# Sliding-window attention plus a quantized gated FFN on eight cores: the 128x128 transposes moved from the DMA queues to TensorE, with another order of the first loads

**Trace summary.** One profiled execution on the slowest core, in us unless ns is written; L12 is line 12 of the kernel. 1 busy time (PEld: TensorE's weight loads), 2 busy tenths in 40 slices (PEclk: granted clock), 3 DMA queues, 4 the chain that ended last, 5 costly groups with the idle time before them and its releaser, 6 DMA issues.

```text
span 2762.8 us, 31586 instructions; the slowest of 8 cores (2729.0 to 2762.8 us)
## 1 busy us (share of the span) xinstructions
PE 2516.2 (91%) x12032; PEld 1181.5 (43%) x12032; DVE 866.3 (31%) x1480; ACT 910.1 (33%) x787; POOL 143.1 (5%) x272
## 2 busy tenths in 40 slices
PE   1988997889789888899999999999999999999998
PEld 0433443445345444444444444444444444444443
DVE  4732254555456555432222222212111110011011
ACT  2533222222122222345555555301333333233331
POOL 0000000000000000000000000000000000000000
PEclk9997898999899999999999999999999999999999
DMA  9996657656765775955555555666444446476571
GB/s 202 249 201 159 162 128 117 148 122 163 129 141 108 171 145 126 188 128 90 116 100 110 107 94 95 131 127 167 77 77 76 77 77 137 76 168 124 121 168 46
DMA packets 446323, 355.47 MB, mean 129 GB/s; under 512 B 357472, under 2 KB 390240, under 8 KB 441440
## 3 DMA queue, kind: packets, MB, share of 16 engines
q0 software_dynamic: 37568, 163.60, 31.1%
q1 hardware_dynamic: 405152, 164.69, 28.3%
q10 hardware_dynamic: 3456, 25.17, 3.4%
HBM read 345.01 MB, written 54.53 MB: 145 GB/s over the span
## 4 chain that ended last, share of the span: by engine, by line
PE 71%; DMA 10%; DVE 6%; issue 6%; ACT 4%; SPq 2%; DVEq 0%; ACTq 0%
PE pa L325 13%; PE pa L334 12%; PE pa L270 11%; PE sc L402 10%; DMA AR<-AR 9%; PE pa L267 7%; PE pa L402 4%; PE pav L304 3%; DVE sc L512 3%; PE sc L352 3%; PE sc L289 2%; PE pav L402 2%; ACT L676 1%; DMA AR<-x_tm 1%; SPq L764 1%
## 5 line engine op out<-in xcount | busy, mean ns | idle before, releaser
L325 PE MATMUL pa<-AR 128*128 128x512 bf16 x2048 | 471.2, 384 | 49.9 <-ACT SIL L676 47.8
L645 ACT ACTIVATE AR<-sc,smx 128x2176 bf16<-128x2176 f32 x128 | 265.5, 2074 | 661.8 <-DVE smx L515 517.4
L652 ACT ACTIVATE AR<-AR 128x2048 bf16<-128x2048 bf16 x192 | 359.1, 1904 | 334.1 <-DMA AR<-wd 234.3
L334 PE MATMUL pa<-AR 128*128 128x512 bf16 x2048 | 462.9, 379 | 0.0
L270 PE MATMUL pa<-AR 128*128 128x512 bf16 x1696 | 395.1, 389 | 0.8 <-ACT AR L610 0.8
L547 DVE TENSOR_TENSOR AR<-pa,SIL 128x512 bf16<-128x512 f32 x128 | 88.6, 692 | 791.5 <-PE pa L334 606.0
L325 PEld LDWEIGHTS pa<-AR 128*128 128x128 bf16 x2048 | 198.8, 99 | 299.8 <-issue 76.9
L512 DVE CUSTOM_DVE_ANT_0 sc<-sc,MASK 128x1920 f32<-128x1920 f32 x128 | 276.9, 2163 | 124.3 <-PE sc L289 124.2
L334 PEld LDWEIGHTS pa<-AR 128*128 128x128 bf16 x2048 | 200.4, 98 | 241.6
L402 PE MATMUL sc<-AR 128*128 128x512 bf16 x1280 | 286.7, 379 | 0.0
L267 PE MATMUL pa<-AR 128*128 128x512 bf16 x1216 | 277.5, 383 | 0.0
(11 more groups left out here) (77 smaller groups left out, 1442.7 us busy)
## 6 DMA issues: line engine op xcount, KB each, us to landing
AR<-wg POOLq DMA_DIRECT2D x64, 512.0 KB, 5.2
AR<-wu POOLq DMA_DIRECT2D x64, 512.0 KB, 7.2
AR<-wd POOLq DMA_DIRECT2D x64, 512.0 KB, 5.8
AR<-x_tm ACTq DMA_DIRECT2D x24, 1024.0 KB, 7.8
d_v<-AR SPq DMA_DIRECT2D x24, 512.0 KB, 3.4
d_k<-AR SPq DMA_DIRECT2D x24, 512.0 KB, 4.1
AR<-d_k POOLq DMA_DIRECT2D x16, 768.0 KB, 7.2
AR<-d_v POOLq DMA_DIRECT2D x16, 768.0 KB, 6.7
```

The source lines that it names most:

```text
L325: mm = e.matmul(BANK[6], AR[:, w0:w0 + 128], tokens(0, qb, k), start=(k == 0), stop=(k == DC - 1))
L334: mm = e.matmul(BANK[7], AR[:, w0:w0 + 128], tokens(0, qb, k), start=(k == 0), stop=(k == DC - 1))
L645: e.activation(AR[:, p0:p0 + KEYS], SC[:, 0:KEYS], AF.Exp, bias=smx[:, c0 + 1:c0 + 2], scale=-1.0, accum_out=smx[:, c0 + 2:c0 + 3]).then_i ...
L652: e.sign(AR[:, w0:w0 + 2048], AR[:, w0:w0 + 2048]).then_inc(s_sign, 1)
```

**Timings so far.**

| what | before |
|---|---|
| time, median of 3 runs | 2750.85 us (2749.33 to 2754.81) |
| the profiled execution's own time | 2764.31 us |
| its span, slowest core (core 7) | 2762.8 us (cores: 2729.0 to 2762.8) |
| TensorE matmuls (PE) busy | 2516.2 us, 91% of the span |
| VectorE (DVE) / ScalarE (ACT) busy | 866.3 us / 910.1 us |
| mean of one weight load (PEld) | 98 to 105 ns |
| DMA packets, of these under 512 B | 446,323, 357,472 |
| chain that ended last: TensorE / DMA | 71% / 10% of the span |

**Computes.**

```python
def reference(x, Wq, Wk, Wv, Wo, W_g, W_u, W_d):        # x: (2, 4096, 2048)
    xn = _layernorm(x)
    # attention: 16 heads of 128, a causal window of 2048 keys
    q, k, v = (xn @ Wq), (xn @ Wk), (xn @ Wv)             # split by heads
    scores = einsum('bqhd,bkhd->bhqk', q, k)
    mask = (diff < 0) | (diff >= 2048)
    attn = softmax(where(mask, -inf, scores) / sqrt(128))
    s = einsum('bhqk,bkhd->bqhd', attn, v) @ Wo
    # FFN: rows of xn normalized and rounded to 127 levels, weights replaced by their sign
    xq = activation_quant(rms_norm(xn))
    p = silu(xq @ sign(W_g).T) * (xq @ sign(W_u).T)       # hidden size 8192
    g = silu(p @ sign(W_d).T)
    return x + s * g
```

**Change tried.** Every transpose becomes a TensorE operation against a 128x128 identity matrix, into PSUM, from where ScalarE or VectorE copies it to SBUF: 16 for each of the 24 normalized tiles, 16 for each of the 8 quantized tiles, and 17 for each of the 128 probability tiles, in parts of 8, 8 and 1 that share one PSUM bank. Together these are 384 + 128 + 2,176 = 2,688 transposes. The lists of steps place them between the matmuls; the gate matmuls of the tiles that carry attention are split in two halves around the scores, and the SiLU comes before the exponential. The token tiles are now taken in order 0 to 23 rather than own tiles first, and x is loaded by the Sync queue instead of ScalarE's. The first values' weights come in eighths that the first unit waits for one after the other, and they are issued once the first x tile has landed. The quantized rows are stored transposed and read back with a plain load. The core of the diff:

```diff
-BLOCKS = [("v", 0, 4), ("k", 0, 4), ("q", 0, 0), ("v", 0, 5), ("k", 0, 5), ("q", 0, 1),
-          ("v", 0, 0), ("k", 0, 0), ("v", 0, 1), ("k", 0, 1), ("k", 0, 2), ("k", 0, 3), ("v", 0, 2), ("v", 0, 3)]
+BLOCKS = [(kind, 0, b) for b in range(4) for kind in "vk"]
+BLOCKS += [("v", 0, 4), ("k", 0, 4), ("q", 0, 0), ("k", 0, 5), ("q", 0, 1), ("v", 0, 5)]
...
-TILES = list(range(16, 24)) + list(range(16))
-NOWN = 8
+OT0 = 16
+
+
+def tile_at(i):
+
+    if i < 4:
+        return i
+    return (36, 39, 41, 43)[i - 20] if i >= 20 else max(4, 2 * i - 5)
...
+PARTS = [(0, 8), (8, 16), (16, 17)]
...
-    at = {10 + 28 * j: ("s", j) for j in range(96)}
-    at.update({20 + 28 * (2 * p + 3): ("av", p) for p in range(47)})
+
+    at = {}
+    for j in range(96):
+        at[4 + 28 * j] = ("s", j)
+        if j < 95:
+            for part, m in enumerate((2, 10, 20)):
+                at[4 + 28 * (j + 1) + m] = ("t", j, part)
+    for p in range(47):
+        at[4 + 28 * (2 * p + 2) + 26] = ("av", p)
...
-        steps.append(("gu", n))
+        j = 96 + n // 2
         if n % 2 == 0 and n < 64:
-            j = 96 + n // 2
-            steps.append(("s", j))
-            if j % 2 == 1:
-                steps.append(("av", (j - 3) // 2))
-        if n == 63:
+
+            steps += [("g", n, 0, 8), ("s", j), ("g", n, 8, 16)]
+        else:
+            steps.append(("g", n, 0, 16))
+        if n == 64:
             steps.append(("last",))
-        if n == 65:
-            steps.append(("av", 63))
+        if n <= 65:
+            steps += [("t", j - 1, 0), ("u", n), ("t", j - 1, 1)] if n % 2 == 0 else [("t", j - 1, 2), ("u", n)]
+            if n % 2 == 1 and j % 2 == 0:
+                steps.append(("av", (j - 2) // 2))
+        else:
+            steps.append(("u", n))
...
+        PT = PAV[:].bitcast(BF16)
...
+                    if u == 0 and k % 2 == 0:
+                        e.wait_ge(s_w0[k // 2], 16)
...
+            def transpose_block(bank, c0, n):
+
+                for r in range(n):
+                    tr = e.transpose(bank[:, r * 128:(r + 1) * 128],
+                                     AR[:, c0 + r * 128:c0 + (r + 1) * 128], IDN[:])
+                return tr
+
+            def transpose_xn(i):
+                e.wait_ge(s_xn, i + 1)
+                for h in range(2):
+                    if i > 0:
+                        e.wait_ge(s_tne, 2 * i - 1 + h)
+                    tr = transpose_block(BANK[4 + h].bitcast(BF16), xnb_col(i % 2) + h * 1024, 8)
+                tr.then_inc(s_tn, 1)
...
+            def bank_free(j, part):
+
+
+                if j % 2 == 0 and part == 0 and j >= 2:
+                    e.wait_ge(s_cx, j // 2)
+                elif 3 * j + part > 0:
+                    e.wait_ge(s_pt, 3 * j + part)
+
+            def transpose_p(j, part):
+                r0, r1 = PARTS[part]
+                if part == 0:
+                    e.wait_ge(s_nrm, j + 1)
+                bank_free(j, part)
+                transpose_block(PT, p_col(j % 2) + r0 * 128, r1 - r0).then_inc(s_t, 1)
+
             def values(p):
                 h, t0 = p // 4, 2 * (p % 4)
-                for j in (2 * p, 2 * p + 1):
-                    e.wait_ge(s_ptl[j % 4], 16 * (j // 4 + 1))
+                e.wait_ge(s_pt, 3 * (2 * p + 2))
...
+            def evict_part(j, part):
+                r0, r1 = PARTS[part]
+                c0 = pt_col(j % 4)
+                if part == 0 and j >= 4:
+                    e.wait_ge(s_av, j // 2 - 1)
+                e.wait_ge(s_t, 3 * j + part + 1)
+                e.copy(AR[:, c0 + r0 * 128:c0 + r1 * 128], PT[:, 0:(r1 - r0) * 128]).then_inc(s_pt, 1)
...
-                e.dma_start_transpose(out=AR[:, xn_col(tt):xn_col(tt) + 2048].rearrange("p (c n) -> p c n", c=DC),
-                                      in_=AR[:, xnb_col(i % 2):xnb_col(i % 2) + 2048]).then_inc(s_tn[i % 2], 16)
+            def load_x(i):
+                e.dma_start(out=x_buf(i), in_=x_tm[i * 128:(i + 1) * 128, :]).then_inc(s_x[i % 3], 16)
...
-                e.dma_start_transpose(out=AR[:, pt_col(j % 4):pt_col(j % 4) + KEYS].rearrange("p (r n) -> p r n", n=128),
-                                      in_=AR[:, p_col(j % 2):p_col(j % 2) + KEYS]).then_inc(s_ptl[j % 4], 16)
...
-            load_quarter("v", 0)
+
+            e.wait_ge(s_x[0], 16)
+            for c in range(8):
+                e.dma_start(out=AR[:, WB + c * 1024:WB + (c + 1) * 1024],
+                            in_=wv[0, :, c * 1024:(c + 1) * 1024]).then_inc(s_w0[c], 16)
+            e.wait_ge(s_x[2], 16)
             load_quarter("k", 0)
+            e.wait_ge(s_x[0], 16 * 4)
             load_quarter("q", 0)
```

More of the change, by code:

```diff
@@ L37, in xn_col, with xnb_col @@
 def xn_col(tt):      return tt * 2048
-WA, WB, WX = 49152, 57344, 12 * 2048
+WA, WB = 49152, 57344
 ATT = 65536
 def x_col(s):        return ATT + s * 4096
-def xnb_col(s):      return ATT + 12288 + s * 2048
-def xqb_col(s):      return ATT + 16384 + s * 2048
-XC = ATT + 20480
+def xnb_col(s):      return ATT + 8192 + s * 2048
+XQB = ATT + 12288
+XC = ATT + 14336
+WX = ATT + 18432
 def kh_col(s):       return ATT + s * 3072
@@ L75, with quantized_at, beside_normalization @@
          ("k", 3): 144, ("q", 3): 168, ("v", 3): 192}
-TILES = list(range(16, 24)) + list(range(16))
-NOWN = 8
-def evicted_after(i):
-    return 3 * max(0, i - 3) if i < 12 else 24 + 2 * (i - 11)
-def beside_projections():
-    at = {10 + 28 * j: ("s", j) for j in range(96)}
-    at.update({20 + 28 * (2 * p + 3): ("av", p) for p in range(47)})
+OT0 = 16
[3 more added lines that the diff above has]
+    return (36, 39, 41, 43)[i - 20] if i >= 20 else max(4, 2 * i - 5)
+def quantized_at(i):
+    return tile_at(i + 2) if i < 22 else (45, 48)[i - 22]
+def evicted_after(i):
+    return max(0, tile_at(i + 1) - 1) if i < CT - 1 else 44
+def beside_normalization():
+    steps = []
+    for u in range(UNIT0 + 1):
+        steps += [("tq", i) for i in range(OT0, CT) if quantized_at(i) == u]
+        steps += [("tn", i) for i in range(CT) if tile_at(i) == u]
+        steps.append(("unit", u))
+    return steps[:-1]
+PARTS = [(0, 8), (8, 16), (16, 17)]
+def beside_projections():
+    at = {}
[6 more added lines that the diff above has]
+        at[4 + 28 * (2 * p + 2) + 26] = ("av", p)
     steps, done = [], 0
@@ L172, in build_program @@
         SIL = sb("SIL", [128, 2 * 512], F32)
+        IDN = sb("IDN", [128, 128], BF16)
         bn6 = sb("bn6", [128, 2 * 24], F32)
@@ L184, in f32, with x_buf @@
             return AR[:, c0:c0 + 2 * n].bitcast(F32)
+        def x_buf(i):
+            return MASK[:, 0:4096].bitcast(F32) if i % 3 == 2 else f32(x_col(i % 3), 2048)
         def tokens(base, block, k):
@@ L194, in build_program @@
         s_w = {WA: sem("s_wa"), WB: sem("s_wb"), WX: sem("s_wx")}
-        s_tn = [sem(f"s_tn{i}") for i in range(2)]
-        s_xqs = [sem(f"s_xqs{i}") for i in range(2)]
+        s_id = sem("s_id")
+        s_w0 = [sem(f"s_w0{c}") for c in range(8)]
+        s_xqs = sem("s_xqs")
         s_xqt = sem("s_xqt")
@@ L201, in build_program @@
         s_vl = [sem(f"s_vl{i}") for i in range(2)]
-        s_ptl = [sem(f"s_ptl{i}") for i in range(4)]
         s_cxst = [sem(f"s_cxst{i}") for i in range(2)]
@@ L218, in build_program @@
         s_xq = sem("s_xq")
+        s_tn = sem("s_tn")
+        s_tne = sem("s_tne")
+        s_tq = sem("s_tq")
+        s_tqe = sem("s_tqe")
         s_pg = sem("s_pg")
@@ L227, in build_program @@
         s_nrm = sem("s_nrm")
+        s_t = sem("s_t")
+        s_pt = sem("s_pt")
         s_av = sem("s_av")
@@ L252, in project @@
                 base, n = QUARTER[kind, g]
-                bank = BANK[u % 8] if u < UNIT0 else BANK[6 + u % 2]
+                bank = BANK[u % 4] if u < UNIT0 else BANK[6 + u % 2]
                 if k0 == 0:
-                    e.wait_ge(s_w[base], 16 * (n + 1))
-                    if 8 <= u < UNIT0:
-                        e.wait_ge(s_ev0, u - 7)
+                    if base != WB:
+                        e.wait_ge(s_w[base], 16 * (n + 1))
+                    elif n > 0:
+                        e.wait_ge(s_w[base], 16 * n)
+                    if 4 <= u < UNIT0:
+                        e.wait_ge(s_ev0, u - 3)
                     elif UNIT0 <= u < UNIT0 + 2:
                         e.wait_ge(s_ev0, UNIT0)
+                        e.wait_ge(s_tqe, CT - OT0)
                     elif u >= UNIT0:
@@ L281, in scores @@
                     e.wait_ge(s_ev0, UNIT0)
+                    e.wait_ge(s_tne, 2 * CT)
                 if t == 0:
@@ L291, in scores, with transpose_xq @@
                 mm.then_inc(s_s, 1)
+            def transpose_block(bank, c0, n):
[10 more added lines that the diff above has]
+                tr.then_inc(s_tn, 1)
+            def transpose_xq(i):
+                e.wait_ge(s_xq, i - OT0 + 1)
+                if i > OT0:
+                    e.wait_ge(s_tqe, i - OT0)
+                for h in range(2):
```

(167 more changed lines are left out.)

38 lines of the change are left out of this document (12 added, 26 removed).

**After the run.** The edit saved 1.6% of the run time.

The changed kernel takes 2712.83 us (median; 2710.63 to 2713.19) against 2752.83 us: a ratio of 0.9844, 95% interval 0.9803 to 0.9884. That is 40 us less, where 74 us were forecast. One execution, in which the cores of one die ran at a lower granted clock, is left out of the range and of the ratio, and such executions are left out of the times and ratios of the experiments too. The profiled execution took 2710.63 us, with spans of 2698.2 to 2709.1 us on the cores.

What follows compares the result with a forecast made beforehand. TensorE, busy in 91% of the span, was taken as the bound: about 222 us removed less 148 us of added transposes gave 74 us net, from 2751 to about 2677 us, range 2630 to 2735 us.

Steps and rivals of the forecast that it cites:

- 91 and 17 us of waits: TensorE's waits for transposed probabilities (91 us) and, after the start, for transposed tokens (17 us), forecast to go.
- 40 us of clock: Granted clock won back by a TensorE without long gaps: perhaps 80 us below full clock, half counted, 40 us.
- 148 us: Time added on TensorE by 2,688 transposes, taken at 55 ns each.
- the SiLU's 48 us: TensorE's waits for the SiLU, placed behind an exponential on ScalarE: 48 us forecast to go.
- the start's 26 us: Wait before TensorE's first matmul: about 35 of 61 us stays for first x tile and weights, gain 26 us.
- The feared price of a whole weight load: Other side: each transpose about 100 ns, 269 us added, time about 2800 us; chance of slower by over 0.2%: 0.10.
- What would be removed, 222 us: Sum of TensorE's removed waits on probabilities, tokens, SiLU and the start, plus regained clock: about 222 us.
- 182 us were put: The part of the 222 us that is TensorE's removed waits, without the 40 us of clock.
- several matmuls lie between a transpose and its use: Reason given for TensorE's waits to go: operands come from short copies, with several matmuls between transpose and use.
- The base: The 2751 us from which the net 74 us was subtracted to reach about 2677 us.

**Why the prediction had the direction right and the size wrong.**

**The main cause of the outcome.** The kernel became faster because the scores beside the gate matmuls moved into the middle of the gate group, so that the exponential is over before the next SiLU is due. That placement alone, on the old kernel with all its DMA transposes, took it from 2753 to 2690 us (ratio 0.9767) and shortened the gate-and-attention stage by 63 us. The headline of the change, all transposes on TensorE, took part of that back: with the probabilities transposed by DMA again the changed kernel took 2673 us instead of 2713 us. In the gate stage the 33 x 17 = 561 transposes cost 31.1 us (559.8 against 590.9 us), 55 ns each, and bought nothing: TensorE's waits in that stage had been 47.8 us for the SiLU and 1.1 us for something else, none for probabilities. Beside the projections 95 x 17 = 1,615 of them cost about 90 us at that price and, by the difference, saved about 74 us of waits and clock (854.1 us with DMA transposes, 869.9 us without).

**How far the direction was luck.** By the forecast's own terms the transposes about paid for themselves (91 and 17 us of waits and 40 us of clock against 148 us), and the gain was the SiLU's 48 us and the start's 26 us. Measured, the transposes of the probabilities alone lose 40 us. The sum still came out faster because the SiLU's term, which the forecast did not tie to the placement of the scores, gave more than it was put at.

**The SiLU's waits, 48 us: right in kind, too small, and for another reason.** They went, and TensorE's busy time in the stage fell with them, on core 7 from 572.0 to 558.5 us for the same matmuls: the stage lost 63 us on the mean where only the placement was changed. The forecast had them go because operands now come from short copies; they went with all transposes still on the DMA queue. The exponential was in front of the SiLU because it was itself late: within a step ScalarE already did the SiLU first. What the change moves is the scores, by half a gate group and an up group, some 5 us earlier.

**A transpose at 55 ns, 148 us in all: right.** Eight start 0.44 us ahead of the next matmul, and the gate stage gives 31.1 us / 561 = 55 ns. The feared price of a whole weight load (about 100 ns) did not come: a load takes 98 ns here too, but the 2,368 loads of the largest group of transposes keep the loader busy for 157 us, where one after the other they would take 232 us, and they run beside the matmuls. The Trainium skill, "TensorE: Matmul & The Clock Gate", section "PE-mode transpose", gives about 275 ns for a 128x128 transpose in one kernel. Here 219 ns is the mean duration of one and 55 ns the time from its start to the next one's, and the second is what a stream pays.

**What would be removed, 222 us: too large by 19 us on the core it was taken from.** On the slowest core TensorE's idle time fell from 247 to 87 us, by 160 us where 182 us were put. Of the difference, 15.3 us are a new kind of wait, 23 stops for the scaling of the probabilities, which the argument "several matmuls lie between a transpose and its use" left out: the transpose has a producer too. For the clock 40 us were put; the busy time fell by 43 us beside the transposes (2516.2 us, plus 149 us of transposes, less the 2622.0 us measured). That is a difference, and how much of it is the clock was not separated. So 160 + 43 - 149 = 54 us on that core.

**The base: the step that failed most quietly.** The rows were of the worst core of one execution, and that execution took 2764 us, 13 us above the median of 2751 us from which the forecast subtracted these waits. That is why 54 us on this core are 40 us between the medians. Waits on DMA transposes differ by core: for probabilities they were 62.5 to 91.3 us, 74 us on the mean, and 91 us was used. The stage beside the projections took 846 to 886 us by core before and 870 us on every core after: four of the eight cores were 8 us or more faster there before. In this stage the slowest core, which sets the time, gained 16 us; the mean lost 5 us.

**The start: 61 us to 35 us; right, but given back in the same stage.** The first transposes started at 17.9 us, the first projection matmuls at 22.1 us, and they waited piece by piece for the weights' eighths until about 39 us; TensorE was idle for 30 of the first 40 us. The stage as a whole ended only 8 us earlier on the slowest core and 15 us on the mean (the same code before gave 308 us in one execution and 299 us in another, so a part of that is spread). It holds 512 transposes, 28 us, and its tail, where the own tiles now come last, stalls: with two buffers for the quantized rows and one store taken forward it ended 11 us earlier on the mean, and the kernel took 2699 us. The rest of the tail was not separated.

**What stays open.** Beside the projections the run with DMA transposes was 9 us faster on the mean than the old kernel with its scores moved (854 and 863 us): on the mean its waits for probabilities are 22 us shorter (52 against 74 us), those of the scores for the exponential 14 us longer. Why is open; the reload of the quantized rows, a plain load in one and a DMA transpose in the other, lies in that stage, but was not isolated. The start's order of loads was not undone by itself. DMA transposes of probabilities together with two buffers were not tried.

**What to carry to other kernels.**

Take a change apart by stage before adding it up: work that is added to the engine that bounds the kernel pays only in the stage whose wait it removes, and here 31 us were spent in a stage without such a wait. Where an engine waits for a short operation behind a long one, look for what made the long one late; moving its input forward cost nothing and gave 63 us. Take waits on DMA from all cores, not from the slowest core of one execution, and subtract them from that same execution's time.

**What the runs showed of the hardware.**

The stage with 1,615 transposes in 870 us ran at a granted clock of 1.00, the 2.4 GHz level, where the same stage with DMA transposes stood at 0.93 to 0.96, a mean of stretches at 2.4 and 1.2 GHz. One of the low stretches, on core 7 of the kernel before, lies behind a wait of 16.7 us for a DMA transpose: the timeline of TensorE, then the window around the end of that wait, at half of full speed, and one 6 us after the wait, at full speed again.

```profile
454.20 3.57 PE L304 MATMUL pav<-AR 128*128 128x256 bf16 x16 [16.70 <-DMA AR<-AR]
```
```profile
452.00:457.00 5.00, 2.80 (x14) 1.98 (x15) 0.00 (x0) 2.17 (x2) 0.00 (x0) 0.50 0.64 106
460.00:465.00 5.00, 5.00 (x25) 2.30 (x24) 2.95 (x4) 0.00 (x0) 0.00 (x0) 1.00 0.57 147
```

A matmul of 128 columns with weights of its own, a transpose among them, takes 55 ns of a full stream here and one of 512 columns 216 ns (eight in 1.73 us), though the mean durations of single ones in the profile are 219 and 379 ns.

The time of a stage fed by DMA transposes differed by up to 40 us between cores that run the same program (846.3 to 885.8 us); with the transposes on TensorE the eight cores agreed to 0.2 us.
